# Attention stacks re-ordered, read back from memory in three blocks of 24 rows, keys written once per part

### What does this kernel compute?

```python
h  = einsum('bsd,bdh->bsh', x, cond_W[cat]) + cond_b[cat][:, None]
q, k, v = split_heads(h @ Wq.T + bq), ...              # 16 heads of 8
q_lr = einsum('bhtd,hdr->bhtr', q, Wq_lsr); k_lr = ... # rank 32
scores = einsum('bhir,bhjr->bhij', q_lr, k_lr) / sqrt(32)
scores = where(causal_mask, -inf, scores)
y = softmax(scores) @ v
x = x + y @ Wo.T + bo
x = x + experts(diffuse(x))        # silu(u)*v, W1, W2, W3, top 2 of 8
```

### What does the change do?

Row (a, d, b) of a stack, with a the query part, d the dimension and b the key part, now holds query part a and key part b; before, the order was (b', a, d) with the key part shifted against the query part. Every key part is written to the scratch tensor once instead of once or twice. Each stack is read back by three transfers of 24 rows; a query block waits for its own part only, a key block for all three. TensorE waits for all six. W1 and W2 are issued ahead of the first trip, as in the kernel before.

```diff
-        k_trip = nc.dram_tensor("k_trip", [PAIRS, 2 * PARTS - 1, DH, H, 2 * T], BF16).ap()
+        k_trip = nc.dram_tensor("k_trip", [PAIRS, DH, PARTS, H, 2 * T], BF16).ap()
...
                     sp.wait_ge(part_cp[a], p)
                     sp.dma_start(q_trip[p, a].rearrange("d h t -> h d t"), qk_parts[:, p, a, 0, :])\
-                      .then_inc(q_out[p], 16)
-                    for row in ([a, a + PARTS] if a < PARTS - 1 else [a]):
-                        sp.dma_start(k_trip[p, row].rearrange("d h t -> h d t"), qk_parts[:, p, a, 1, :])\
-                          .then_inc(k_out[p], 16)
-
-                sp.wait_ge(q_out[p], 16 * PARTS)
-                sp.dma_start(stack_of(p, 0), q_trip[p].rearrange("(g a) d h t -> g (a d) h t", g=1)
-                             .to_broadcast([PARTS, PARTS * DH, H, 2 * T])).then_inc(q_in[p], 16)
-                sp.wait_ge(k_out[p], 16 * (2 * PARTS - 1))
+                      .then_inc(q_out[p][a], 16)
+                    sp.dma_start(k_trip[p, :, a].rearrange("d h t -> h d t"), qk_parts[:, p, a, 1, :])\
+                      .then_inc(k_out[p], 16)
 
                 row = H * 2 * T
-                first = k_trip[p]
-                sp.dma_start(stack_of(p, 1),
-                             bass.AP(first.tensor, first.offset, [[DH * row, PARTS], [row, PARTS * DH], [1, row]]))\
-                  .then_inc(k_in[p], 16)
+                for a in range(PARTS):
+                    block = slice(PARTS * DH * a, PARTS * DH * a + PARTS * DH)
+                    first = q_trip[p, a]
+                    sp.wait_ge(q_out[p][a], 16)
+                    sp.dma_start(stack_of(p, 0)[block],
+                                 bass.AP(first.tensor, first.offset, [[row, DH], [0, PARTS], [1, row]]))\
+                      .then_inc(q_in[p], 16)
+                sp.wait_ge(k_out[p], 16 * PARTS)
+                for a in range(PARTS):
+                    block = slice(PARTS * DH * a, PARTS * DH * a + PARTS * DH)
+                    sp.dma_start(stack_of(p, 1)[block], k_trip[p].rearrange("d a h t -> (d a) (h t)"))\
+                      .then_inc(k_in[p], 16)
...
-                    pe.wait_ge(q_in[p], 16)
-                    pe.wait_ge(k_in[p], 16)
+                    pe.wait_ge(q_in[p], 16 * PARTS)
+                    pe.wait_ge(k_in[p], 16 * PARTS)
```

More of the change, by code:

```diff
@@ L279, in adaln_attention_reaction_moe @@
         rest_done = sem("rest_done")
-        q_out = [sem(f"q_out{p}") for p in range(PAIRS)]
+        q_out = [[sem(f"q_out{p}_{a}") for a in range(PARTS)] for p in range(PAIRS)]
         k_out = [sem(f"k_out{p}") for p in range(PAIRS)]
```

### Where does the old version spend its time?

The page is one execution under the profiler, slowest core; times in us unless marked ns, Lnnn a source line. Parts: engine busy times, 40 slices in busy tenths (PEclk is TensorE's granted clock), DMA queues, the critical chain, the costliest instruction groups (busy, mean ns, idle before and its releaser), DMA issues.

```text
span 170.3 us, 3925 instructions
## 1 busy us (share of the span) xinstructions
PE 153.7 (90%) x1313; PEld 127.9 (75%) x1313; DVE 129.7 (76%) x386; ACT 95.6 (56%) x370; POOL 35.9 (21%) x74
## 2 busy tenths in 40 slices
PE   6997799805997999999999999999999999999982
PEld 6774455403565888888888888888888899989972
DVE  3549987931786777877989677878987779889883
ACT  0306799940487777776658766667567733332320
POOL 7924692292011210003101000050010013010000
PEclk9999999995699999999999999999999999999999
DMA  3779548113321321111101000000100000000001
GB/s 94 200 165 350 149 107 207 79 79 103 83 67 81 131 95 35 67 81 81 52 6 31 2 4 0 0 4 0 33 6 0 2 4 0 0 25 12 0 0 31
DMA packets 11016, 10.49 MB, mean 62 GB/s; under 512 B 1316, under 2 KB 10020, under 8 KB 10564
## 3 DMA queue, kind: packets, MB, share of 16 engines
q1 hardware_dynamic: 9524, 9.70, 18.7%
q10 hardware_dynamic: 1152, 0.43, 1.0%
q0 software_dynamic: 320, 0.12, 0.9%
HBM read 8.15 MB, written 2.10 MB: 60 GB/s over the span
## 4 chain that ended last, share of the span: by engine, by line
PE 73%; DMA 14%; DVE 4%; SPq 3%; ACT 2%; issue 2%; POOL 1%; DVEq 0%; POOLq 0%; ACTq 0%
PE ps_y L1203 17%; DMA stacks<-k_trip 11%; PE ps_uv L1189 10%; PE ps_uv L1190 7%; PE ps_uv L1191 7%; PE ps_t L1131 7%; PE ps_m L1145 5%; PE ps_s L1112 3%; PE ps_s L1119 3%; DMA cond_b_sb<-in_L_cond_b_dram 2%; SPq L348 1%; DMA q_trip<-qk_parts 1%; PE ps_s L1158 1%; ACT probs L543 1%; PE ps_s L1174 1%
## 5 line engine op out<-in xcount | busy, mean ns | idle before, releaser
L543 ACT ACTIVATE probs<-ps_s,neg_max 128x128 f32<-128x128 f32 x128 | 45.2, 371 | 12.1 <-DVE neg_max L681 11.5
L1189 PE MATMUL ps_uv<-duT_hi,w_hi 128*128 128x256 f32 x104 | 34.1, 328 | 0.0
L1203 PE MATMUL ps_y<-w_sb,hidden 128*128 128x128 f32 x208 | 32.8, 281 | 0.3 <-DVE acc L851 0.3
L828 DVE SCALAR_TENSOR_TENSOR silu_u<-tanh_u,ps_uv 128x256 f32<-128x256 f32 x48 | 20.2, 420 | 14.8 <-ACT tanh_u L575 14.1
L575 ACT ACTIVATE tanh_u<-ps_uv 128x256 f32<-128x256 f32 x52 | 20.1, 387 | 16.7 <-PE ps_uv L1191 15.1
L1191 PE MATMUL ps_uv<-duT_hi,w_lo 128*128 128x256 f32 x104 | 29.2, 281 | 0.0
L1190 PE MATMUL ps_uv<-duT_lo,w_hi 128*128 128x256 f32 x104 | 29.2, 280 | 0.0
L1203 PEld LDWEIGHTS ps_y<-w_sb,hidden 128*128 128x128 f32 x208 | 27.3, 191 | 0.7 <-issue 0.5
L543 ACT ACTIVATION_READ_ACCUMULATOR probs<-ps_s,neg_max 128x1 f32 x128 | 27.0, 211 | 0.0
L554 ACT ACTIVATE probsT<-ps_t 128x512 f32<-128x512 f32 x24 | 14.4, 599 | 17.7 <-PE ps_t L1131 17.7
L1189 PEld LDWEIGHTS ps_uv<-duT_hi,w_hi 128*128 128x128 f32 x104 | 19.6, 188 | 3.8 <-issue 3.6
(11 more groups left out here) (180 smaller groups left out, 253.3 us busy)
## 6 DMA issues: line engine op xcount, KB each, us to landing
w_nat<-in_L_ffn_W_dram SPq DMA_DIRECT2D x2, 1024.0 KB, 7.0
stacks<-q_trip SPq DMA_DIRECT2D x3, 576.0 KB
stacks<-k_trip SPq DMA_DIRECT2D x3, 576.0 KB
k_trip<-qk_parts SPq DMA_DIRECT2D x15, 64.0 KB, 3.1
q_trip<-qk_parts SPq DMA_DIRECT2D x9, 64.0 KB, 3.8
x_nat<-in_x_dram SPq DMA_DIRECT2D x2, 256.0 KB, 3.4
out_dram<-result SPq DMA_DIRECT2D x4, 128.0 KB, 1.8
cond_w_sb<-in_L_cond_W_dram SPq DMA_DIRECT2D x6, 64.0 KB, 3.3
```

What stands on the lines that cost most here:

```text
L543: last = nc.scalar.activation(probs[:, g % 2, c, :], ps_s[g % 2][:, T * c:T * c + T], ACT.Exp, bias=neg_max[:, g % 2, c:c + 1], accum_out= ...
L828: nc.vector.scalar_tensor_tensor(silu_of(f, s), tanh_u[:, s % 2, :], 1.0, uv_bank(f, s)[:, 0:2 * T], ALU.add, ALU.mult).then_inc(silu_done, 1)
L1189: mm(into, w_hi, duT_hi[:, :], start=True, stop=False)
L1203: last = mm(ps_y[e % 2][:, D * b:D * b + D], hidden_of(f, s)[:, b, :], w3_sb[:, e, c, :], start=c == 0 and b == 0, stop=c == 1, skip_group ...
```

### How fast was the old version?

| what | value |
|---|---|
| median of 3 runs | 172.96 us (172.87 to 173.07) |
| profiled execution: time, span | 172.05 us, 170.3 us |
| TensorE busy (matmul) | 153.7 us, 90% |
| VectorE, ScalarE busy | 129.7 us (76%), 95.6 us (56%) |
| stacks<-k_trip on the chain that ended last | 11% of the span |
| exponential of one head, and the read of its sum, mean | 371 ns, 211 ns |
| trip reads, KB each | 576.0, three of queries and three of keys |
| k_trip writes, q_trip writes | 15 and 9 of 64.0 KB |

### What was expected?

TensorE was taken to bound the kernel nearly everywhere, a transfer around the first trip through memory. From 173.0 us, 6.5 us of wait and 1.2 us of clock were subtracted, giving 165.3 us, range 163.0 to 167.6.

### Faster or slower?

Run time went down by 4.5%.

| | before | after |
|---|---|---|
| median of four runs, us | 172.93 (172.87 to 173.07) | 165.00 (164.74 to 165.54) |
| ratio of the times, 95% interval | | 0.9545 (0.9517 to 0.9573) |
| profiled execution: time, span, us | 172.05, 170.3 | 165.24, 163.5 |
| chain that ended last: TensorE, transfers, VectorE | 73%, 14%, 4% | 78%, 2%, 13% |

The kernel is 7.9 us faster by the medians and 6.8 us by the two profiled executions; the profiled one of before took 0.9 us less than the median of before.

A forecast was written before the change was run, and what follows sets the result against it.

The forecast's parts named there:

- TensorE waited for them: Before pair 1's scores: TensorE's wait of 6.5 us for the key stack goes wholly.
- three engines of sixteen: First trip's reads, 33.0 to 40.1 us: outermost dimension of three keeps them on three engines, 25 GB/s each, about 15 us.
- The stacks' arrival: First trip: the stacks should be there at about 30 us, ahead of the 33.6 us at which TensorE asks.
- the price of the issues: First trip's reads: four more are issued at about 0.87 us each, so 3.5 us.
- 6 us for the bytes: First trip's reads: with eight engines or more, the same bytes take about 6 us at the same rate.
- The clock: Behind the wait: granted clock, 0.69 for 8.3 us, stays up; worth up to 2.6 us, 1.2 us counted.
- ScalarE's exponentials: Stretch behind the wait: they take over as the limit, so only 1.2 of the clock's 2.6 us count.
- Later trips: Trips after the first: they never hold TensorE up.

### Why was the prediction right, and where one term was not?

**Main cause: the first trip's reads ran on few DMA engines, and TensorE waited for them.** A trip brings the query and key stacks of one pair back from the scratch tensor in memory; the first is pair 1's. Before, TensorE stood idle for 6.55 us, from 33.57 to 40.12 us, for pair 1's key stack; after, pair 1's scores start at 33.30 us without a wait. That is 6.82 us earlier, and the spans of the two profiled executions differ by 6.8 us (170.3 and 163.5 us). The forecast of 165.3 us rested on it, and 165.0 us were measured.

**Why the reads were slow.** The prediction read three engines of sixteen out of a DMA share (the mean busy share of the sixteen DMA engines) of 0.19 and traced them to an outermost dimension of three. The runs bear this out from both sides. With the reads alone in plain blocks of 24 rows, and the old row order and five key writes kept, the kernel took 165.75 us, and the share was 0.87 while the stacks and W3 came in. With all of the change but an outermost dimension of three in each read, it took 172.25 us, with the wait back at 7.4 us, the share at 0.19 and the rate at 78 GB/s. So neither the writes that were saved nor the row order made the time, and the smaller transfers did so only because a block's read can have eight or 24 entries outermost.

The Trainium skill, page "DMA: Bandwidth & Descriptors", section "Why a DMA increments its semaphore by 16 and not by 1", says that a transfer uses the largest number of engines up to 16 that divides the slowest dimension of both its access patterns, and its section "Rules for kernel authors" says that a leading broadcast of c copies confines a transfer to at most c engines. The traces agree: that gives three engines before (three against 72 partitions; 3/16 is 0.19, as measured), eight for the new query blocks and 12 for the new key blocks. The windows of the kernel after show both, in its third trip, whose query blocks were issued from 50.5 to 53.1 us and whose key blocks from 53.1 to 54.4 us:

```profile
52.00:54.00 2.00, 2.00 (x23) 1.68 (x22) 1.97 (x8) 1.78 (x7) 0.69 (x3) 1.00 0.52 143
54.00:56.00 2.00, 2.00 (x21) 1.84 (x20) 1.49 (x6) 1.15 (x7) 0.00 (x0) 1.00 0.77 176
```

The shares 0.52 and 0.77 stand beside 8/16 and 12/16. They are means: single slices of 1 us in these 4 us have 0.49, 0.56, 0.87 and 0.66.

**The stacks' arrival and the price of the issues.** The prediction put the stacks at about 30 us, ahead of 33.6 us. The trace after has no landing time for them; they were there by 33.30 us, since nothing waited. Its 6 us for the bytes took the rate of each engine as unchanged, 25 GB/s or 200 GB/s with eight; in the third trip the rate was 143 GB/s at a share of 0.52, some 17 GB/s an engine. The four extra reads were put at 0.87 us each, 3.5 us. The six issues took 3.50 us together (20.06 to 23.60 us) against 1.59 us for the two of before, so the extra was 1.9 us. Neither decided anything.

**The clock: the wrong term.** The prediction took 1.2 us more for the clock, as part of 2.6 us, on the ground that the clock after the wait was 0.69 for 8.3 us. That the clock cost time is right: the kernel before, with 70 transposes that nobody reads put into the wait, kept its granted clock at 1.00 in the profiled execution and took 170.91 against 172.75 us, and the stretch from pair 1's scores to the first expert shrank from 15.11 to 13.04 us. With 50 such transposes, the seven executions that kept their clock (0.997 to 1.00) have a median of 170.7 us, the three that lost it for a while (0.985 to 0.990) one of 171.8 us. But in the trace after this gain is not there: that stretch takes 15.08 us although the clock is 1.00. The step that failed is what takes over as the limit, and how much. It was put down to ScalarE's exponentials, which were to leave 1.2 us of the gain; the two traces leave 0.03 us, and from 33.6 to 38.7 us the chain of the kernel after goes through VectorE:

```profile
33.55 0.67 DVE probsT L692
34.22 1.24 DVE w_lo L878
35.46 0.60 DVE probsT L692
36.06 0.60 DVE neg_max L683
36.66 0.17 DVE inv_sum L713
36.89 1.17 issue
38.06 0.68 DVE probsT L692
```

The wait had been of use: VectorE did the split of an expert weight (w_lo) in it. Its timeline before:

```profile
34.37 1.31 DVE L876 TENSOR_TENSOR w_lo<-w_nat,w_hi 128x512 fp32r<-128x512 f32 x1
42.03 0.69 DVE L690 COPY probsT<-ps_t 128x512 f32<-128x512 f32 x1 [6.34 <-PE ps_t L1131]
...
43.51 0.23 DVE L718 COPY inv_rep<-inv_sum 128x128 f32<-128x128 f32 x1
```

and after:

```profile
34.15 1.32 DVE L878 TENSOR_TENSOR w_lo<-w_nat,w_hi 128x512 fp32r<-128x512 f32 x1
...
36.85 1.29 DVE L720 COPY inv_rep<-inv_sum 128x128 f32<-128x128 f32 x1
...
39.94 0.68 DVE L878 TENSOR_TENSOR w_lo<-w_nat,w_hi 128x512 fp32r<-128x512 f32 x1
```

After, this split of 1.32 us stands in front of copies that TensorE needs, and the copy of the inverse sums, 0.23 us before, takes 1.29 us (TensorE waits 1.00 us for it). It now falls beside a split on GpSimd; GpSimd's timeline after:

```profile
36.80 1.25 POOL L484 TENSOR_TENSOR w_lo<-w_nat,w_hi 128x512 fp32r<-128x512 f32 x1
```

The ledger of the two traces up to the first expert: 6.55 us of wait gone, 0.27 us of earlier start, 2.07 us of clock gained, and 15.08 - 13.04 = 2.04 us lost again while the clock was 1.00, together 6.85 us. Most of the earlier start is not the change's: 0.23 us of it is there by 8.5 us, long before the first trip. The 2.04 us are put down to work, VectorE's above all, that used to lie under the wait. The 1.31 us of the split and the 1.06 us that the copy grew by were read from the timelines; no run took them away, so this cause and their shares are argued and not shown.

**The sum.** The traces have 6.8 us, the medians 7.9 us; the prediction had 7.7 us. Of the difference of 1.1 us between the two, 0.9 us is that the profiled execution of before was under that kernel's median, and this goes with the clock. It had a mean granted clock of 0.980. Of the 26 executions of this kernel that were timed beside the experiments, eight had 0.98 and a median of 172.2 us (171.55 to 172.76), and 18 had 0.964 to 0.970 and a median of 172.8 us (172.48 to 173.59). So most executions of the kernel before seem to have paid more for the clock than the profiled one; none of these executions has a trace, so this is not shown. That the forecast came so close to the median is in part luck: in the two traces its clock term comes to nothing, and what it is worth between the medians stays open.

**Later trips.** They were forecast to matter nothing, as TensorE never waited for them. The stretch from the first expert to the end is 115.1 us in both traces, so this held.

### What carries over to other kernels?

Read the DMA share of a stretch in sixteenths: a long transfer at a constant 0.19 is three engines, and the outermost dimension of its access patterns (a broadcast or a wrap of three) is the place to look, before its size or its start. When a wait goes, count what other engines did under it: here all that the better clock gave was lost again in the two traces, most likely to VectorE's work, which the wait had hidden. A trace is one execution: the granted clocks of the other runs tell whether it is a typical one. A filler on an idle TensorE, and a variant that keeps everything but the outermost dimension, tell such terms apart at the cost of a few lines.

### What did the runs show of the hardware?

- The issue of a write can stall for microseconds behind reads on three engines. Timeline of SyncE before, the first write of the second trip:

```profile
31.50 8.40 SPq L345 DMA_DIRECT2D q_trip<-qk_parts  x1
```

and after:

```profile
31.27 0.60 SPq L345 DMA_DIRECT2D q_trip<-qk_parts  x1
```

With the outermost dimension of three in the changed kernel it was 9.20 us. The instruction ended at 39.9 us, about when the first trip's reads did (40.0 us). Such reads alone are not enough for it: behind the second trip's reads of the kernel before, also on three engines, the next write was issued at 48.24 us in 0.57 us, and the others by 60 us took at most 2.21 us each. W3 was issued between the first trip and the stalled write, and not there. Why the issue stalls is not visible in the traces.
- More engines did not read in proportion: 78 GB/s at a share of 0.19 is 26 GB/s an engine, 143 GB/s at 0.52 is 17, and 176 GB/s at 0.77 is 14. No run tells why.
- The clock can fall after the idle time is over. In the profiled execution with 50 transposes TensorE was idle from 38.2 to about 40.7 us, the clock was still 1.00 until 42 us and then 0.50, the lower of its two levels (1.2 GHz), for some 3 us of work. It can also fall without a long wait: with the reads alone in blocks, no idle time of TensorE ahead of the fall was over 1.0 us, and the clock was 0.71 from 39 to 40 us and 0.50 to 42 us. The kernel after, with the same 1.0 us of idle time, kept 1.00 in the profiled execution and had a mean of 0.985 in another. The Trainium skill, page "TensorE: Matmul & The Clock Gate", section "Part 1: The HAM clock gate", says that the gate follows how busy the array has been recently; the traces agree so far, in that the fall came after a stretch with little TensorE work (0.19, 0.00 and 0.12 us in the three 1 us slices from 38 to 41 us with 50 transposes).
- VectorE's operations between buffers on the chip took longer beside a busy GpSimd: in the trace after, the weight split took 1.32 us at 34.15 us and 0.68 us at 39.94 us, when GpSimd was idle (from 39.2 to 41.6 us). The copy of the inverse sums took 1.28 and 1.29 us in the two kernels in which it fell beside a split on GpSimd (the whole change, and the reads alone in blocks) and 0.23 us in the other four kernels, where GpSimd was idle. In the trace after it ended at 38.14 us, 0.09 us behind GpSimd's split.
